# Six norm buffers, kernels on 128 partitions, stores on other queues and joint scales in the preparation of a fused convolution and FFN kernel

## What was changed

The loads of fc2 and down_w go in chunks of 256 rows through six buffers, two in the old place and four in space that fc1, its transpose and expert leave. Fc2 is loaded after up_w and x instead of before. The gram of a chunk counts for itself, and only the first of the ten stands ahead of the K products. The K products are made four channels at a time with 128 rows of output, of which the four diagonal blocks of 32 rows are taken, by ScalarE and VectorE, so that K lies on 128 partitions with 16 channels each. The phase shift of a quarter turn is put into the bias of the sine, and ScalarE makes sines and exponentials between earlier chunks. The transposes of z come ahead of W1. K's high part is stored by GpSimd's queue, the low part by ScalarE's, in four DMAs each, and ScalarE's queue loads the first slab. The five scales of the weights are made in one chain on five columns.

```diff
-        down_raw = [arena.view(Q_AT + 8192 * k, F32, 2, L) for k in range(2)]
-        fc2_raw = arena.view(Q_AT, F32, CL, L)
+        norm_raw = [arena.view(at, F32, 2, L) for at in (Q_AT, Q_AT + 8192, RING + 8192, RING + 16384, RING + 24576,
+                                                         RING + 32768)]
...
+        def own_block(u, i):
+
+            return ring[R * i:R * i + R, u % 2, :].rearrange("p (q j r) -> p q j r", q=4, j=4)[:, :, i, :]
+
+        def store_k(eng, part, k, done):
+            for i in range(4):
+                dst = bass.AP(k_dram, (part * H + i) * KPAD + P, [[R, R], [4 * KPAD, 16], [1, R]])
+                eng.dma_start(dst, k[R * i:R * i + R, :, :]).then_inc(done, 16)
...
-            sp.dma_start(fc2_raw, fc2_w.rearrange("(c p) m -> p c m", p=P)).then_inc(fc2_in, 16)
...
-            sp.dma_start(gate_raw[:, 0:KT, :], gate_w.rearrange("(c p) e -> p c e", p=P)).then_inc(gate_in, 16)
             load_x_pair(sp, x, x0, 0, x_in)
-
-            sp.wait_ge(pad_ready, 1)
-            for part in range(2):
-                sp.dma_start(k_dram.ap()[part, :, 0:P], kpad0[0:H, :]).then_inc(k_out, 16)
-            for d in range(KT):
-                sp.wait_ge(grams, 1 if d < 2 else d)
-                rows = down_w[2 * d * P:2 * (d + 1) * P, :]
-                sp.dma_start(down_raw[d % 2], rows.rearrange("(c p) m -> p c m", p=P)).then_inc(down_in[d % 2], 16)
-            sp.wait_ge(k_split, 2)
-            for part, k in enumerate((k_hi, k_lo)):
-                sp.dma_start(bass.AP(k_dram, part * H * KPAD + P, [[R, R], [KPAD, H], [1, R]]), k).then_inc(k_out, 16)
-            sp.wait_ge(k_out, 64)
-            load_slab(sp, k_dram, slab, 0, slab_in)
+            for n in range(2 + KT):
+                if n == 3:
+                    sp.dma_start(gate_raw[:, 0:KT, :], gate_w.rearrange("(c p) e -> p c e", p=P)).then_inc(gate_in, 16)
+                    sp.wait_ge(pad_ready, 3)
+                    for part in range(2):
+                        sp.dma_start(k_dram.ap()[part, :, 0:P], kpad0[0:H, :]).then_inc(k_out, 16)
+                    for i in range(4):
+                        sp.dma_start(d_at[R * i:R * i + 1, :], D.rearrange("(q o i) -> i o q", i=4, o=1)[i],
+                                     allow_slow_non_contiguous=True).then_inc(d_in, 16)
+                if n == 2:
+                    sp.wait_ge(ring_full, 8)
+                elif 3 <= n < 6:
+                    sp.wait_ge(ring_full, 16)
+                elif n >= 6:
+                    sp.wait_ge(grams, n - 5)
+                src, c = (fc2_w, n) if n < 2 else (down_w, n - 2)
+                rows = src[2 * c * P:2 * (c + 1) * P, :]
+                sp.dma_start(norm_raw[n % 6], rows.rearrange("(c p) m -> p c m", p=P)).then_inc(norm_in[n % 6], 16)
...
             pool.wait_ge(x_in, 32)
             pool.tensor_tensor(x0, x0, x_mask[:, :], ALU.mult).then_inc(x_masked, 1)
+            pool.wait_ge(k_split, 1)
+            store_k(pool, 0, k_hi, k_hi_out)
...
+            def sine(n, t, **shift):
+
                 act.wait_ge(table_asked, n)
-                act.activation(t, t, func, scale=scale).then_inc(table_done, 1)
+                act.activation(t, t, ACT.Sin, scale=-TWO_PI, **shift).then_inc(table_done, 1)
...
-            for k in range(4):
-                w1_chunk(k)
-            table(1, ACT.Sin, b0, TWO_PI)
-            w1_chunk(4)
-            table(2, ACT.Sin, b3, TWO_PI)
-            w1_chunk(5)
-            table(3, ACT.Sin, b4, TWO_PI)
+            w1_chunk(0)
+            w1_chunk(1)
+            act.wait_ge(pad_ready, 3)
+            sine(1, b0, bias=half)
+            w1_chunk(2)
+            sine(2, b3)
+            w1_chunk(3)
+            sine(3, b4, bias=quarter_turn)
             act.wait_ge(decay_asked, 1)
             act.activation(b1, b1, ACT.Exp).then_inc(table_done, 1)
-            table(4, ACT.Exp, b2)
-            w1_chunk(6)
-            w1_chunk(7)
+            act.wait_ge(table_asked, 4)
+            act.activation(b2, b2, ACT.Exp).then_inc(table_done, 1)
+            for k in range(4, KT):
+                w1_chunk(k)
+            for g in range(4):
+                u = 16 + g
+                act.wait_ge(ring_full, u + 1)
+                for i in range(2):
+                    rows = slice(R * i, R * i + R)
+                    ins = act.activation(kf[rows, 4 * g:4 * g + 4, :], own_block(u, i), ACT.Copy)
+                ins.then_inc(ring_free, 1)
+            act.wait_ge(k_scaled, 1)
+            act.activation(k_hi, k_sc, ACT.Copy).then_inc(k_split, 1)
             act.wait_ge(tau_ready, 1)
             act.wait_ge(z_turned, 1)
             act.activation(backwards(arena, 0), x0.rearrange("p (k m) -> p k m", k=KT), ACT.Copy,
                            scale=tau[:, 0:1]).then_inc(x_hi, 1)
-            for g in range(4):
-                u = 16 + g
-                act.wait_ge(ring_full, u + 1)
-                act.activation(kf[:, 16 * g:16 * g + 16, :], ring[0:R, u % 2, :].rearrange("p (h r) -> p h r", r=R),
-                               ACT.Copy).then_inc(ring_free, 1)
-            act.wait_ge(k_scaled, 1)
-            act.activation(k_hi, k_sc, ACT.Copy).then_inc(k_split, 1)
+            act.wait_ge(k_split, 2)
+            store_k(act, 1, k_lo, k_out)
+            act.wait_ge(k_out, 16 * 6)
+            act.wait_ge(k_hi_out, 16 * 4)
+            load_slab(act, k_dram, slab, 0, slab_in)
             act.wait_ge(gate_scaled, 1)
...
+            pe.wait_ge(z_ready, 1)
+            for z in range(4):
+                ins = pe.transpose(z_ps[:, z, :], z_rows[:, z, :], id32[0:H, 0:H])
+            ins.then_inc(z_turned, 1)
...
+            def gram(n):
+
+                pe.wait_ge(norm_in[n % 6], 16 * (n // 6) + 16)
+                which, first, last = (0, 0, 1) if n < 2 else (1, 2, 1 + KT)
+                for c in range(2):
+                    high = norm_raw[n % 6][:, c, :].bitcast(BF16)[:, 1::2]
+                    for g in range(KT):
+                        m = high[:, g * P:g * P + P]
+                        ins = pe.matmul(gram_ps[:, which, :], m, m, start=(n == first and c == g == 0),
+                                        stop=(n == last and c == 1 and g == KT - 1))
+                ins.then_inc(grams, 1)
+
             pe.wait_ge(z_read, 1)
-            for c in range(CL):
-                ins = gram(gram_ps[:, 0, :], fc2_raw[:, c, :], c == 0, c == CL - 1)
-            ins.then_inc(grams, 1)
-
-            def down_gram(d):
-                pe.wait_ge(down_in[d % 2], 16 * (d // 2) + 16)
-                for c in range(2):
-                    ins = gram(gram_ps[:, 1, :], down_raw[d % 2][:, c, :], d == c == 0, d == KT - 1 and c == 1)
-                ins.then_inc(grams, 1)
-
+            gram(0)
             pe.wait_ge(tables, 2)
             for g in range(4):
                 u = 16 + g
                 pe.wait_ge(ring_free, u - 1)
-                for k in range(16):
-                    h = 16 * g + k
-                    ins = pe.matmul(ring[0:R, u % 2, k * R:k * R + R], b3[:, h, :], b0[:, h, :],
-                                    start=True, stop=True)
+                if g >= 2:
+                    pe.wait_ge(kf_taken, g - 1)
+                for k in range(4):
+                    h = slice(16 * g + 4 * k, 16 * g + 4 * k + 4)
+                    ins = pe.matmul(ring[:, u % 2, k * P:k * P + P], b3[:, h, :].rearrange("p h r -> p (h r)"),
+                                    b0[:, h, :].rearrange("p h r -> p (h r)"), start=True, stop=True)
                 ins.then_inc(ring_full, 1)
+                if g == 0:
+                    w1_colsum(KT - 1)
+            up_colsum(2 * KT - 2)
+            up_colsum(2 * KT - 1)
             pe.wait_ge(sums_in, 1)
-            pe.matmul(sk_ps, ones32[0:R, :], abs_sum, start=True, stop=True).then_inc(sums_out, 1)
-            for d in range(KT):
-                down_gram(d)
+            pe.matmul(sk_ps, ones32[:, :], abs_own, start=True, stop=True).then_inc(sums_out, 1)
+            for n in range(1, 2 + KT):
+                gram(n)
...
             t_alpha, t_turns, p1, pq = (z_cols[:, z, :] for z in range(4))
 
             tt(b0, wide(t_turns), steps(count), ALU.mult)
-            link(dve.tensor_scalar(b0, b0, half, None, ALU.add))
-            link(dve.tensor_scalar(b3, b0, MAGIC, MAGIC, ALU.add, ALU.subtract))
-            dve.tensor_tensor(b0, b0, b3, ALU.subtract).then_inc(table_asked, 1)
+            link(dve.tensor_scalar(b3, b0, quarter, MAGIC, ALU.add, ALU.add))
+            dve.scalar_tensor_tensor(out=b0, in0=b3, scalar=MAGIC, in1=b0, op0=ALU.subtract,
+                                     op1=ALU.subtract).then_inc(table_asked, 1)
             dve.tensor_tensor(b1, wide(t_alpha), steps(count), ALU.mult).then_inc(decay_asked, 1)
+            dve.wait_ge(table_asked, 1)
 
...
             dve.wait_ge(table_asked, 3)
             dve.tensor_tensor(b2, wide(sk), steps(count), ALU.mult).then_inc(table_asked, 1)
```

(132 more changed lines are left out.)

1 line of the change is left out of this document (removed).

## The computation

```python
# x (64, 64, 1024): 64 batches, H = 64 channels, L = 1024
A = -exp(log_A_real) + 1j * A_imag;  dtA = A * exp(log_dt)[:, None]
Cs = Cc * (exp(dtA) - 1.0) / A
K = 2.0 * einsum('hn,hnl->hl', Cs, exp(dtA[:, :, None] * arange(L))).real
mask = arange(L) < length[:, None]
u = x * mask[:, None, :]
y = irfft(rfft(u, n=2*L) * rfft(K, n=2*L), n=2*L)[..., :L]      # causal convolution with K
h0 = (y + u * D[:, None]) * mask[:, None, :]
logits = h0 @ gate_w;  routing_weights, _ = top_k(logits, 2)
shared = (relu(h0 @ up_w) ** 2) @ down_w
routed = (((h0 @ fc1_w) @ expert_w) * sum(routing_weights)) @ fc2_w
out = x + layernorm(shared + routed, ln_gamma, ln_beta)
# gate_w 1024x8, up_w 1024x2048, down_w 2048x1024, fc1_w 1024x512, expert_w 512x512, fc2_w 512x1024
```

## Where the time went without the edit

| what | value |
|---|---|
| time, median of 3 runs | 2045.17 us (2044.56 to 2049.83) |
| profiled execution, its own time | 2044.93 us |
| its span | 2043.1 us |
| PE busy | 1826.6 us (89%) |
| DVE busy | 1225.0 us (60%) |
| ACT busy | 693.5 us (34%) |
| mean granted TensorE clock | 0.956 |
| DMA | 437.13 MB, mean 214 GB/s |

### One profiled run, no edit

The page is one execution under the profiler, slowest core; times in us unless marked ns, Lnnn a source line. Parts: engine busy times, 40 slices in busy tenths (PEclk is TensorE's granted clock), DMA queues, the critical chain, the costliest instruction groups (busy, mean ns, idle before and its releaser), DMA issues. The chain is left out here.

```text
span 2043.1 us, 31898 instructions
## 1 busy us (share of the span) xinstructions
PE 1826.6 (89%) x13512; PEld 1236.0 (60%) x13514; DVE 1225.0 (60%) x2024; ACT 693.5 (34%) x818; POOL 273.7 (13%) x207
## 2 busy tenths in 40 slices
PE   6647973989999999999999999999999999999991
PEld 3435861447855587557855786558755785568640
DVE  7589886546853478436943586447843684358404
ACT  5344564123442145213532234214521353223301
POOL 0012000110211102110311121110211031111101
PEclk9668986999999999999999999999999999999996
DMA  9546665879766466655766577646765576646642
GB/s 268 183 144 216 242 237 217 235 250 320 243 226 206 181 236 228 207 180 212 243 217 206 190 243 235 203 175 235 238 206 183 212 243 217 206 180 223 247 155 72
DMA packets 122785, 437.13 MB, mean 214 GB/s; under 512 B 15571, under 2 KB 42259, under 8 KB 95763
## 3 DMA queue, kind: packets, MB, share of 16 engines
q1 hardware_dynamic: 100978, 386.86, 54.2%
q10 hardware_dynamic: 21664, 48.24, 9.6%
HBM read 381.29 MB, written 53.77 MB: 213 GB/s over the span
## 5 line engine op out<-in xcount | busy, mean ns | idle before, releaser
L1479 PE MATMUL banks<-arena 128*128 128x512 f16 x3360 | 756.0, 381 | 39.1 <-DMA arena<-weight_stream 25.2
L1447 PE MATMUL banks<-arena 128*128 128x256 f16 x5880 | 650.2, 273 | 23.0 <-DVE arena L1668 20.5
L1447 PEld LDWEIGHTS banks<-arena 128*128 128x128 f16 x5880 | 572.1, 98 | 98.6 <-DVE arena L1668 18.8
L1479 PEld LDWEIGHTS banks<-arena 128*128 128x128 f16 x3360 | 322.9, 98 | 406.4 <-DMA arena<-weight_stream 25.6
L1781 DVE TENSOR_TENSOR arena<-banks,arena 128x512 f32<-128x512 f32 x80 | 55.2, 690 | 285.5 <-PE banks L1479 284.9
L985 POOL TENSOR_TENSOR arena<-arena 128x256 f32<-128x256 f32 x128 | 135.4, 1087 | 676.0 <-DMA arena<-in_x 653.0
L1712 DVE TENSOR_TENSOR arena<-arena 128x768 f16<-128x768 f32 (+1 forms) x160 | 187.8, 1215 | 19.3 <-ACT arena L1176 10.9
L1350 PE MATMUL wide_bank<-arena 128*128 128x512 f16 (+7 forms) x1344 | 175.4, 287 | 2.1 <-ACT arena L1026 2.1
L1668 DVE TENSOR_TENSOR arena<-banks,arena 128x512 f32<-128x512 f32 x175 | 120.7, 690 | 94.3 <-PE banks L1447 88.3
L1350 PEld LDWEIGHTS wide_bank<-arena 128*128 128x128 f16 x1344 | 118.3, 98 | 71.1 <-ACT arena L1026 2.6
L964 POOL TENSOR_TENSOR arena<-arena 128x512 f16<-128x512 f32 (+1 forms) x34 | 57.3, 1687 | 701.9 <-ACT arena L1061 353.3
(11 more groups left out here) (218 smaller groups left out, 1518.4 us busy)
## 6 DMA issues: line engine op xcount, KB each, us to landing
arena<-weight_stream SPq DMA_DIRECT2D x210, 1280.0 KB, 6.0
arena<-k_padded ACTq DMA_DIRECT2D x62, 512.0 KB, 6.3
arena<-in_x SPq DMA_DIRECT2D x68, 256.0 KB, 4.8
arena<-in_L_ffn_down_w SPq DMA_DIRECT2D x16, 1024.0 KB, 6.7
out<-arena SPq DMA_DIRECT2D x64, 256.0 KB, 3.5
arena<-in_x ACTq DMA_DIRECT2D x60, 256.0 KB, 6.5
weight_stream<-arena SPq DMA_DIRECT2D x30, 512.0 KB, 3.3
arena<-in_L_ffn_up_w SPq DMA_DIRECT2D x26, 512.0 KB, 7.3
```

The source lines that it names most:

```text
L1447: ins = pe.matmul(o, wt[:, a, k, :], ops[:, A_OP[i], m, k, :], start=(i < 3 and k == j == 0), stop=(k == 3 and j == 2), skip_group_check=True)
L1479: ins = pe.matmul(o, hops[:, u, A_OP[i], a, g * P:g * P + P], wt[:, m, :], start=(i < 3 and u == n == 0), stop=(u == UNITS - 1 and n == 2) ...
```

## Forecast, written ahead of the run

The prediction took the preparation before the main loop to be bound by down_w's loads through two buffers. Gains of 10 us there and 1.8 us from joint scales, about 12 us, gave 2032.5 us, range 2026 to 2039 us.

## Timing with the edit

Faster: a run takes 0.54% less time than it did.

The changed kernel took 2033.87 us, the median of 7 runs (2029.64 to 2037.91), against 2044.03 us before (7 runs): a ratio of 0.9946, 95% interval 0.9934 to 0.9958. That is faster by about 11 us. The profiled execution took 2037.91 us, 4 us above the median, with a span of 2036.1 us.

The account below looks back on a forecast made before the run.

Parts of the forecast that it names:

- What bounds the stretch: Preparation before the main loop: not bound by TensorE; the weights for the norms set its end, down_w loading through two buffers.
- The size of that term: Loads of down_w through six buffers: last product ends near 92 us against 102.4 us before, a gain of 10 us.
- The joint scales: End of the preparation: one chain drops two separate chains of 2.3 us, of which about 1.8 us stays after added copies.
- The earlier K sum: Preparation: the kernel's sums on 128 partitions, z transposes ahead of W1, ready some 4 us earlier and no longer holding products.
- The stores on other queues: End of the preparation: K stores start before the down loads end rather than at 95.93 us; earns nothing by itself.
- The feared delay of the first slab: Start of main loop: eight small-run stores take over 20 us, slab comes late, about 2055 us; chance of slower 0.04.
- that the main loop would move forward whole: Main loop after the preparation: it should move forward whole with the summed gain of about 12 us.

## Review

### Why the prediction held, and which step of it failed

The prediction was 2032.5 us, range 2026 to 2039 us; the kernel took 2033.87 us. Its main reason was right, and some of its steps were not.

**What bounds the stretch: right, and shown.** It said that the loads of down_w through two buffers set the end of the preparation, which is all that runs before the main loop. With the six buffers alone in the kernel before, the kernel took 2033.55 us (0.9938 of before, 0.9918 to 0.9959) and the preparation ended at 101.15 us instead of 112.6 us. With two buffers in place of six and all the rest of the change it took 2051.96 us (1.0036, 1.0023 to 1.0049), and the preparation ended at 117.2 us. The main cause of the measured gain is that the loads of down_w start before their products and no longer wait for two buffers to come free. Loading fc2 later is part of it, but does not do it alone: the kernel with two buffers had it too. Six DMA-idle microseconds before the seven late loads (60 to 66 us) are left in the changed kernel.

**The size of that term: 2 us too small.** It let the seven late loads start near 61 us, at 3.6 us each and 3 us for the stores, and end their last product near 92 us. They were issued from 65.7 us, 4.7 us later, since the W1 products ended only then; with the buffers alone, where ScalarE makes its sines and exponentials later, these products end at 57.9 us. But the loads and stores together took 22.6 us (65.7 to 88.3 us) and not 28, about 3.2 us a load with the stores among them: the DMA engines moved 346 GB/s rather than the 290 GB/s taken from the loads of up_w. In the kernel with the buffers alone the large loads moved 420 GB/s (60 to 66 us). The last product ended 1.7 us after it started, where 3 us had been left for it, at 89.9 us against 102.4 us before. So 12.5 us came where 10 us were forecast (10.4 by its own two times): a late start and a high rate, errors in opposite directions, so that only about 2 us are left of them.

**The joint scales: right.** Forecast 1.8 us; the tail from the last product to the loop fell from 10.2 us to 8.5 us, and with the scales separate it was 10.2 us again.

**The earlier K sum: its timing roughly right, its worth small.** The sum that scales K, which stands ahead of the products, came 3.2 us earlier (73.6 instead of 76.9 us) where some 4 us were forecast. It was to hold the products no longer, but the first of them behind it still starts only at 73.9 us; what is gone is the cost, as the DMA engines have loads to move all that time. With the six buffers and the old K sum on 32 partitions, the last product started 0.8 us later than with the new one, which is less than the 1.4 us by which two kernels with the same instructions differed. The old sum let the DMA engines stand idle from 74 to 78 us with all buffers full; the new one came with later W1 products, and so with idle DMA engines from 60 to 66 us. With two buffers the early sum did not help: the last product started at 106.4 us, against 100.6 us before.

**The stores on other queues: worth nothing, as forecast.** With both parts back on SyncE's queue the changed kernel took 2032.84 us (0.9943, 0.9926 to 0.9959), the same as the changed kernel (0.9946, 0.9934 to 0.9958) within the intervals; with the new queues put into the kernel with the six buffers alone, it took 2034.57 us instead of 2033.55 us. The Trainium skill, "Trainium Kernel Development and Optimization", section Key Constraints, says that DMAs from the queues of SyncE, ScalarE and GpSimd run on the same 16 DMA engines, and that issuing from several only saves issue time. These runs agree: no time was gained by the route. The feared delay of the first slab did not come; its load was issued at 89.5 us, 9 us ahead of the loop.

**The step that failed: that the main loop would move forward whole.** The preparation became 14.2 us shorter (112.6 to 98.4 us), the median time only 10.2 us (11 by the ratio). By the medians the main loop takes 1933.0 to 1935.0 us in the four kernels with the reworked K part that ran several times (1935.9 us in one run of a fifth) and 1929.9 to 1930.7 us in the three without it, and the profiles place the difference, about 4 us, in the loop's first 400 us, in which TensorE waits twice for weights that the loop itself stores and reads back. There one wait was 6.1 to 6.3 us without the rework and 7.0 to 7.1 us with it, which is 0.8 of the 4 us, and the granted clock after the wait ahead of it was 0.70 to 0.74 without the rework and 0.50 to 0.68 with it. The size of the whole is uncertain: by the interval of the ratio (0.9934 to 0.9958) 0.7 to 5.6 of the 14.2 us were lost. The time at which the loop starts is not the cause: with 15 us of idle work put before it, the changed kernel took 2050.37 us, about 4 us more than before, with the loop starting 1.0 us later than before. The route of K's stores is not the cause either: with the old route in the changed kernel the loop took 1934.2 us, and with the new route in the kernel with the buffers alone 1929.9 us. Which part of the rework (K on 128 partitions, the order of the table work, the transposes of z) lengthens the loop, and by what means, stays open. That the forecast came out within 1.4 us is luck in part: the preparation gained 2 us more than forecast and the loop gave 3 to 4 us back.

### What to carry to other kernels

When a stretch ends on a chain of load, use, free, load, first look for windows in which the DMA engines move nothing, and for memory that is already dead in them: here four more buffers, in space that the finished products had left, together with a later load of fc2, gave 2033.55 us, and with the shorter chains beside them 2033.87 us. The chains took 2.7 us more off the preparation, and none of it shows in the kernel's time. Work moved ahead on one engine can delay what frees the buffers: with the sines between the W1 chunks the K sum came earlier, and the loads started later. A shorter chain is worth only what the last wait lets through; with only two buffers for the loads, the same early K sum stood in a kernel that was slower than the old one. Check a gained prologue against the length of what follows: a part of it can be given back in a loop whose code was not touched.

### What the runs showed that was not expected

The reworked K part came with a main loop about 3.5 us longer by the medians (1934.0 against 1930.4 us on average, with a scatter of 1 to 2 us in each), in instructions that the change does not touch; no cause was found.

A VectorE operation of two tensors took nearly twice its time while GpSimd worked on a tensor. The timeline of after, VectorE:

```profile
52.88 4.10 DVE L598 TENSOR_TENSOR arena<-arena 128x2048 f32<-128x2048 f32 x1
56.90 2.28 DVE L601 TENSOR_TENSOR arena<-arena 128x2048 f32<-128x2048 f32 x1
```

The same view, GpSimd:

```profile
51.89 2.94 POOL L326 TENSOR_TENSOR arena<-arena,x_mask 128x1024 f32<-128x1024 f32 x1 [47.33 <-DMA arena<-in_x]
```

Two operations of the same shape took 4.10 us beside GpSimd's 2.94 us and 2.28 us alone. The longer one overlaps GpSimd's for 1.95 us (52.88 to 54.83 us) and is 1.82 us longer. The Trainium skill, "GPSIMD Engine Reference", section 1, Specifications, has GpSimd share its SBUF interfaces with VectorE, with contention for instructions that have two SBUF inputs; the two rows agree. It lay on the way to the K tables in both kernels (three such operations took 8.77 us before, beside GpSimd's 2.85 us) and explains no difference between them.
